# Pair stage of a graph and slice-attention kernel: the y transposes move from behind the first half of the w transposes to behind the logits

## The edit

The block that transposes y, with its two waits, now stands ahead of `token_sums(0)` and `turn_w(0)`. Nothing else is touched.

```diff
                     logits(1)
-                    token_sums(0)
-                    turn_w(0)
                     n, r2, r4, gslot, t0 = at_pair(turn, j, 5)
                     if inside(n, PAIRS):
                         at_least(pe, yTL_ready, n)
...
                                 last = pe.transpose(bank[BY][:, t * D + k * P:t * D + (k + 1) * P],
                                                     y[:, r2, t, k * (P + 1):k * (P + 1) + P], ident[:, :])
                         last.then_inc(y_turned, 1)
+                    token_sums(0)
+                    turn_w(0)
                     token_sums(1)
                     turn_w(1)
```

## The computation

```python
# graph layer: x1 = x + relu(h @ W + b) / norm, h = [layernorm(x), mean of neighbours]
x = x + _L0_gnn_ref(_layernorm(x), edge_index, W, b)
# attention layer on y = layernorm(x1), 8 heads, 64 slices
x_mid = (y @ W_x + b_x)
slice_weights = softmax((x_mid @ W_slice + b_slice) / temp)      # w
slice_norm = slice_weights.sum(over rows)
slice_token = einsum('bhnc,bhng->bhgc', y @ W_fx + b_fx, slice_weights)
...
out_x = einsum('bhgc,bhng->bhnc', out_slice, slice_weights)
return x + out_x @ W_out + b_out
```

## Where the time went without the edit

| What | before |
|---|---|
| median of 3 runs | 2610.11 us (2609.5 to 2614.9) |
| profiled execution: its own time / its span | 2610.24 us / 2607.9 us |
| PE busy, whole span | 2501.4 us (96%) |
| DVE busy | 2336.2 us (90%) |
| ACT busy | 1842.0 us (71%) |
| POOL busy | 1874.8 us (72%) |
| 600 to 900 us (pair stage): PE / DVE / ACT / POOL busy | 300.00 / 286.13 / 267.77 / 291.73 us |
| granted TensorE clock, 600 to 900 us | 1.00 |
| idle of PE in front of `yTL`'s first user (L1079) | 4.2 us |
| idle of PE in front of `wL`'s first user (L1097) | 2.6 us |

### One profiled run, no edit

How to read it: one execution, slowest core, us unless ns; L and a number is a source line. 1 busy time by engine, 2 the same in 40 slices (tenths; PEclk the granted TensorE clock), 3 DMA queues, 4 the chain that set the end, 5 groups by cost and what they waited for, 6 DMA issues and landing times. The chain is left out here.

```text
span 2607.9 us, 54153 instructions
## 1 busy us (share of the span) xinstructions
PE 2501.4 (96%) x14435; PEld 2143.1 (82%) x14435; DVE 2336.2 (90%) x4740; ACT 1842.0 (71%) x3546; POOL 1874.8 (72%) x1613
## 2 busy tenths in 40 slices
PE   6887599999999999999999999999999899999999
PEld 5666488888888888888888888888887688888888
DVE  6877599999999999999999999999998588888888
ACT  3444488888888888888898988989897333333332
POOL 6777599999999999999999999999999100000000
PEclk9999799999999999999999999999999899999999
DMA  7995334343333434343433334343432799999996
GB/s 272 354 353 208 134 122 160 140 159 147 149 149 148 158 142 155 145 160 138 159 147 151 147 149 156 144 154 145 161 134 91 271 377 377 381 375 377 376 382 257
DMA packets 152447, 541.28 MB, mean 208 GB/s; under 512 B 18710, under 2 KB 20104, under 8 KB 152398
## 3 DMA queue, kind: packets, MB, share of 16 engines
q1 hardware_dynamic: 141480, 515.50, 51.9%
q0 software_dynamic: 9504, 24.39, 3.0%
q10 hardware_dynamic: 1414, 0.83, 0.1%
HBM read 272.53 MB, written 269.70 MB: 208 GB/s over the span
## 5 line engine op out<-in xcount | busy, mean ns | idle before, releaser
L1285 PE MATMUL banks<-MLH,wTH 128*128 128x512 f32 x1568 | 545.2, 393 | 3.2 <-DVE MLH L1337 3.2
L891 POOL TENSOR_TENSOR wL<-w,wH 128x1024 fp32r<-128x1024 f32 x196 | 471.4, 2405 | 2.8 <-ACT wH L1029 2.7
L1286 PE MATMUL banks<-MLH,wTL 128*128 128x256 f32 x1568 | 440.0, 281 | 0.0
L1364 ACT ACTIVATE wTH<-wTg 128x2048 fp32r<-128x2048 f32 x98 | 188.0, 1918 | 351.3 <-PE banks L1286 351.3
L906 POOL TENSOR_TENSOR w<-e,erec 128x1024 f32<-128x1024 f32 x196 | 374.4, 1910 | 0.3 <-DVE erec L986 0.3
L1285 PEld LDWEIGHTS banks<-MLH,wTH 128*128 128x128 f32 x1568 | 295.2, 188 | 68.7 <-ACT MLH L1382 3.5
L1079 PE MATMUL banks<-CL,yTH 128*128 128x512 f32 x784 | 326.2, 416 | 4.2 <-DVE yTL L991 4.1
L1097 PE MATMUL banks<-wL,yH 128*128 128x512 f32 (+1 forms) x784 | 326.3, 416 | 2.6 <-POOL wL L891 2.6
L1099 PE MATMUL banks<-wH,yL 128*128 128x512 f32 (+1 forms) x784 | 312.0, 398 | 0.0
L1080 PE MATMUL banks<-CH,yTL 128*128 128x512 f32 x784 | 310.0, 395 | 0.0
L1081 PE MATMUL banks<-CH,yTH 128*128 128x512 f32 x784 | 309.5, 395 | 0.0
(11 more groups left out here) (203 smaller groups left out, 6698.2 us busy)
## 6 DMA issues: line engine op xcount, KB each, us to landing
wT_s<-wT SPq DMA_DIRECT2D x196, 512.0 KB, 3.2
wTg<-wT_s SPq DMA_DIRECT2D x98, 1024.0 KB, 7.1
nbr<-fill SPq DMA_DIRECT2D x98, 512.0 KB
ns<-nbr SPq DMA_DIRECT2D x98, 512.0 KB, 4.9
x_s<-x SPq DMA_DIRECT2D x98, 512.0 KB, 2.7
x1g<-x_s SPq DMA_DIRECT2D x98, 512.0 KB, 9.0
xs<-in_x SPq DMA_DIRECT2D x97, 512.0 KB, 3.8
out_x<-res SPq DMA_DIRECT2D x97, 512.0 KB, 6.0
```

What stands on the lines that cost most here:

```text
L891: pool.tensor_tensor(wL[:, r2, :], w[:, r2, :], wH[:, r2, :].bitcast(F32), ALU.subtract).then_inc(wL_ready, 1)
L1285: pe.matmul(to[:, :], wTH[:, r, at], MLH[:, k, :], start=(k == 0), stop=False)
L1286: last = pe.matmul(to[:, D:2 * D], wTL[:, r, at], MLH[:, k, D:2 * D], start=False, stop=(k == HC - 1))
```

## Measured

Change in run time: +1.7%.

| | before | after |
|---|---|---|
| median | 2609.89 us (4 runs, 2609.5 to 2614.9) | 2654.36 us (4 runs, 2649.05 to 2660.59) |
| ratio after / before | | 1.0166, 95% interval 1.0151 to 1.0181 |
| span of the profiled execution | 2607.9 us | 2650.7 us |
| first to last y transpose of the pair stage | 308.5 to 2010.7, 1702.2 us | 306.1 to 2051.6, 1745.5 us |
| one step between 600 and 1800 us | 8.746 us | 8.992 us |

A forecast was written before the change was run, and what follows sets the result against it. The prediction took TensorE, 99% busy, as the pair stage's limit at 8.76 us a step; a new loop of 6.36 + 0.15 + 0.45 + 1.40 + 0.64 = 9.00 us would add about 48 us over 196 pairs: 2658 us, between 2625 and 2676.

The forecast's parts named there:

- TensorE's own work: Pair stage: no instruction added or removed, y group costs 0.45 us in either place, so TensorE's work stays the same.
- the later w transposes: TensorE, pair stage: first half of the w transposes starts about 0.45 us later, pushing ScalarE's whole row back 0.45 us.
- The ring: New loop between TensorE and ScalarE in each pair's step: 9.00 us, against 8.76 us now.
- ScalarE's stretch: ScalarE from the start of the wT copy to the end of y, without a hole: 6.36 us.
- The sums: First token sums on TensorE, behind the y group in the loop: 1.40 us.
- y at 0.45: y group on TensorE: its own transposes plus a slower first matmul behind them, 0.45 us.
- The signal: Semaphore and weight load from the end of y until the y transposes start: about 0.15 us, an estimate.
- stand idle for some 0.25 us: TensorE in front of the y transposes, in each pair: some 0.25 us idle.
- The forecast's strongest reason for no change at all: y's signal reaches TensorE before its recorded end, first sums hide the rest: loop within 8.75 us, 2610 us; same 0.11.
- each of 196 pairs: Pair stage: TensorE's idle time is paid in each of 196 pairs, about 48 us in all.

## Afterwards

### Why the prediction was right, and where it was off

The main cause: moving the y transposes ahead of the first half of the token sums makes ScalarE and TensorE wait for each other once in every step. ScalarE works in order, and between its copy of the first turned w and the end of `y` it has 6.36 us of work without a hole. TensorE, which now needs `y` before those sums and those w transposes, adds about 0.1 us of signal, about 0.4 us of y transposes, 1.5 us of sums and 0.64 us until the w is turned. That ring of 9.0 us replaces TensorE's own 8.75 us, and the kernel takes 2654.36 instead of 2609.89 us. It is shown by two changes of the ring alone: with TensorE as changed and only ScalarE's `yTH` moved ahead of that copy, out of the ring, the kernel took 2615.01 us (step 8.752 us); with the x transposes moved into the ring, TensorE's work being equal, it took 2739.14 us (step 9.413 us).

Point by point:

- That TensorE's own work would stay the same, as only the order of its instructions changes: right. With the y transposes in the new place and the w transposes straight behind them, ahead of the sums, TensorE ran 1788 matmuls from 600 to 900 us, against 1784 before.
- That the later w transposes would do harm only together with the early y: right. With the order sums, y transposes, w transposes, in which only the w transposes are late, the kernel took 2611.64 us.
- The ring, 9.00 us forecast as the sum of ScalarE's stretch, the signal, the y transposes, the sums and the w transposes: 9.08 and 8.95 in two turns of the trace, 8.992 on average. ScalarE's stretch is the same to 0.01 us. The sums took 1.55 and 1.49 us, not 1.40 (the slower first matmul behind the y transposes is in that number, which the forecast had booked with y at 0.45, measured 0.39 and 0.41). The signal was put at 0.15 with no row behind it and took 0.14 and 0.06. So two terms were a little off, in opposite directions, and the sum came out closer than they did.
- That TensorE would stand idle for some 0.25 us in front of the y transposes: nearly right. Over 120 steps (the 41st to the 160th pair) the mean distance from the last logits matmul to the y transposes is 0.43 us, against 0.24 in the kernel with `yTH` ahead of the copy, a hole of 0.20 us. The y transposes themselves take 0.40 instead of 0.35 us there, which is nearly all of the rest.
- The forecast's strongest reason for no change at all was that the signal might reach TensorE before the recorded end of `y`. It didn't happen: over the same 120 steps the transposes started 0.05 to 0.14 us behind that end.
- The number of steps that pay, "each of 196 pairs", and with it the total: 48 us forecast, 44.5 measured (39 to 47 by the interval of the ratio). From 600 to 1800 us a step pays 8.992 - 8.746 = 0.246 us. From the sixth y group to the last, 190 distances, the changed kernel took 46.2 us more (345.9 to 2051.6 against 351.2 to 2010.7 us). While the pipeline filled, the first five distances took 39.8 us instead of 42.7, 2.9 us less. So the ring is paid for in full from the sixth pair on, and the filling gives 2.9 us back; why it fills faster wasn't followed.

### What to carry to other kernels

On a full engine, the moment at which an operand is ready is not the only question when its user moves earlier. Follow the order of the other in-order engine backwards from that operand to its last wait on the full engine, close the ring, and compare its sum with the period: here 9.0 against 8.75 us. If the ring is longer, shorten it on the other engine, by moving what nobody in the ring needs (here the `yTH` copy, which starts 0.49 us before its successor) out of it; and judge the full engine by the count of its instructions in a fixed stretch, not by its busy time.

### What the runs showed of the hardware that wasn't expected

A very small VectorE operation, `shift` (2 numbers a partition, both inputs in SBUF), took 1053 ns in the median before and 485 ns after. In each kernel it ends when GpSimd's x operation ends: from 600 to 1800 us, in all 138 records before and all 134 after, the two ends lie 0.013 to 0.025 us apart. Before, VectorE and then GpSimd:

```profile
1002.42 1.06 DVE L933 SCALAR_TENSOR_TENSOR shift<-mv,roots 128x2 f32<-128x2 f32 x1
```

```profile
1002.15 1.31 POOL L899 TENSOR_TENSOR x<-unit,xs 128x512 f32<-128x512 f32 x1
```

and after:

```profile
1007.91 0.49 DVE L933 SCALAR_TENSOR_TENSOR shift<-mv,roots 128x2 f32<-128x2 f32 x1
```

```profile
1007.10 1.29 POOL L899 TENSOR_TENSOR x<-unit,xs 128x512 f32<-128x512 f32 x1 [0.19 <-ACT unit L1046]
```

The ends are 1003.48 and 1003.46 before, 1008.40 and 1008.39 after. So at least 0.57 us of the record of `shift` before is a wait, and its length tells where in GpSimd's operation it fell. The Trainium skill ("SBUF — State Buffer", Who interferes with whom) says that a VectorE instruction with two SBUF inputs contends with a GpSimd instruction that reads SBUF, and that the shared ports are an exclusive lock; these four rows agree, as GpSimd's operation starts first and `shift` ends 0.01 to 0.02 us behind it.

In the kernel after, `shift` records 0.57 us less in each of some 33 steps from 600 to 900 us, 19 us in all, and this part of VectorE's busy time before was no work. It isn't a full account of the fall from 286.13 to 267.89 us: the stretch also holds 2.8% fewer steps (an estimate of 7 us for the other operations), while other records grew, as `yTL` from 629 to 692 ns and `esum` from 1186 to 1220 ns in the median. What lengthened those wasn't followed.
